# One transfer for the gate, value and down weights at the head of its queue, the small pack on the other queue

## The chip, the cores and the metric

The kernel runs on all 8 cores of one Trainium2 chip. Each core takes 2 of the 16 batch elements and works alone; nothing is exchanged. The metric is the device time of the slowest core, in microseconds (us).

## The reference

Each batch element is a 128 x 128 block x (128 positions, 128 features), and four layers follow each other on it, all steered by a conditioning vector of 32 values. Only the first is touched by the change; cut to what matters:

```python
# layer 0: a gated MLP with a ternary down projection, on x (B, 128, 128)
scale = cond @ norm_w.T + 1.0
h = x * (scale[:, None, :] * rsqrt(mean(x * x) + 1e-6))
val, gate = split(h @ up_w.T, 2)            # 512 each
h = val * gelu(gate)
y = act_quant(h) @ weight_quant(down_w).T   # weight_quant needs mean(abs(down_w))
x = y + x
# layer 1: attention block with 16 heads and an MLP, gates from cond and fside
# layer 2: layernorm with a tanh bias from cond
# layer 3: adapter whose two 128x128 matrices come from cond (1 MB of weights each, twice)
```

## The kernel before, in words

The program is written out by hand, engine by engine, with a semaphore for each hand-over; every engine runs its own list in order. All activations stay in SBUF. Loops run over b, the two batch elements of the core; the order of TensorE's list interleaves them.

**Queues.** SP issues the weights in this order (L217 to L229): small (32 x 386, the layer-0 norm, t1 and lin weights with cond), gateT, valT and downT (128 x 512 f32 each, 2 KB rows), wt2, wb, wdd in two halves, wc, wdu in two halves, wa. ACT issues x (128 x 256), cpk (the column vectors) and rows, and then loads its function table and goes to work (L637 to L643). Each transfer has a semaphore of its own.

**The start of the kernel.** TensorE (PE) first runs 7 warming matmuls (L358) without waiting. It then waits for small and multiplies norm_w with cond (L361, `scale0`), waits for x and transposes it (L366), runs three filling matmuls (`busy(3)`, L353), and comes to the two up projections of b = 0: `up(0, 1)`, the gate half, and `up(0, 0)`, the value half (L375). Each is one f32 matmul of 128 x 128 by 512, which the profile shows as two passes. `up` waits for `hT` (the transposed x times scale0, written by DVE at L784) and for its half of the weights. Meanwhile ACT squares x (L647), and POOL makes the reciprocal root from it (L253, L255). ACT's `gelu(0)` (L652) reads the gate half and scales by the root; DVE's `hidden(0)` (L791, tile `hid`) multiplies it with the value half; the largest value, the step and `hq` (L673) follow, which are then turned (L397) and multiplied with the ternary down weights (L404).

**The down weights.** In ACT's list behind `gelu(0)` the sum of the absolute down weights (L663, `down_abs`) waits for downT. PE adds it over the partitions (L388) ahead of `up(1, 1)`, and DVE makes the ternary weights `down16` from it (L828, L831). Behind the sum ACT has the first vectors of layer 1 (L668), which need cpk.

Of the kernel before, what the change touches and what calls it, by code (L numbers as in the profile page):

```python
# [26 lines left out]
P = 128  # L27
D = 128
FF = 512
NF = FF // D  # L30
# [36 lines left out]
def build_program(nc, t_in, out):  # L67
    ctx = ExitStack()
    with ctx:
        def sb(name, shape, dt=F32):  # L70
            return ctx.enter_context(nc.sbuf_tensor(name, shape, dt))
# [18 lines left out]
        small = sb("small", [CD, NSM])  # L90
        rows = sb("rows", [P, NR])
        rowb = sb("rowb", [P, 4 * D])
        wup = sb("wup", [P, 2 * FF])
        wdown = sb("wdown", [P, FF])
        down_abs = sb("down_abs", [P, FF])
        down_up = sb("down_up", [P, FF], F16)
        down16 = sb("down16", [P, NF, D], F16)
# [68 lines left out]
        dT = sb("dT", [P, S, P])  # L166
        fin = sb("fin", [P, S, D])

        names = """ld_cpk ld_small ld_x xT_done ld_gate ld_val ld_down ld_wt2 ld_wb ld_rows ld_wc ld_wa
            ld_wdd1 ld_wdd2 ld_wdu1 ld_wdu2 out_written  # L170
            const_ready rows_zero spread_done rowb_ready ones_ready eps_ready ident_ready ident16_ready pads_ready ones_pad_ready hl_zero hl_ready
            sel_part sel_ready scale0_done vec1_done scale0_ready hT_ready ms_ready mse_ready rinv_ready
# [11 lines left out]
        s = {n: ctx.enter_context(nc.semaphore(n)) for n in names}  # L184
# [8 lines left out]
        def bank(b, i, n=P, at=0):  # L193
            return pb[b][:, i, at:at + n]
# [19 lines left out]
        @block.sync  # L214
        def _(sp):

            sp.dma_start(small[:, :], t_in["small"]).then_inc(s["ld_small"], 16)  # L217
            sp.dma_start(wup[:, FF:2 * FF], t_in["gateT"]).then_inc(s["ld_gate"], 16)
            sp.dma_start(wup[:, 0:FF], t_in["valT"]).then_inc(s["ld_val"], 16)
            sp.dma_start(wdown[:, :], t_in["downT"]).then_inc(s["ld_down"], 16)  # L220
            sp.dma_start(wt2[:, :], t_in["wt2"]).then_inc(s["ld_wt2"], 16)
            sp.dma_start(wb[:, :], t_in["wb"]).then_inc(s["ld_wb"], 16)
            for n, (w, src) in enumerate(((wdd, "wdd"), (wdu, "wdu"))):
                for m in range(2):
                    steps = slice(m * GI // 2, (m + 1) * GI // 2)
                    sp.dma_start(w[:, steps], t_in[src][:, steps]).then_inc(s[("ld_wdd", "ld_wdu")[n] + str(m + 1)], 16)
                if n == 0:
                    sp.dma_start(wc[:, :], t_in["wc"]).then_inc(s["ld_wc"], 16)
            sp.dma_start(wa[:, :], t_in["wa"]).then_inc(s["ld_wa"], 16)  # L229

            for n in range(2):
                sp.wait_ge(s["turns_ready"], n + 1)
                for g in range(S):
                    sp.dma_start(w_own[HALF * g:HALF * (g + 1), n].rearrange("k b d -> k (b d)"), w_turns[:, n, g, :]
                                 ).then_inc(s[("wd_own", "wu_own")[n]], 16)
            for b in range(S):
                sp.wait_ge(s["fin_ready"], b + 1)
                sp.dma_start(out[b], fin[:, b, :]).then_inc(s["out_written"], 16)
            sp.wait_ge(s["out_written"], 16 * S)
# [109 lines left out]
        def _(pe):  # L349
# [21 lines left out]

            def up(b, j):
                pe.wait_ge(s["hT_ready"], b + 1)
                pe.wait_ge(s[("ld_val", "ld_gate")[j]], 16)
                pe.matmul(bank(b, j, FF), hT[:, b, :], wup[:, j * FF:(j + 1) * FF], start=True, stop=True  # L375
                          ).then_inc(s["u_done"], 1)

            up(0, 1)
            up(0, 0)

            pe.wait_ge(s["scale0_ready"], 1)
            for n, c0 in enumerate((S_T1, S_LIN)):
# [5 lines left out]
            pe.matmul(bank(1, BC, 1), ones[:, :], wmean[:, WM_SUM:WM_SUM + 1], start=True, stop=True  # L388
                      ).then_inc(s["dtot_done"], 1)
            up(1, 1)  # L390

            def turned_hidden(b):
# [241 lines left out]

        @block.scalar
        def _(act):
            act.dma_start(x[:, :, :], t_in["x"]).then_inc(s["ld_x"], 16)  # L637
            act.dma_start(cpk[:, :], t_in["cpk"]).then_inc(s["ld_cpk"], 16)
            act.wait_ge(s["rows_zero"], 1)
# [19 lines left out]

            gelu(0)  # L660

            act.wait_ge(s["ld_down"], 16)
            act.activation(down_abs[:, :], wdown[:, :], ACT.Abs, accum_out=wmean[:, WM_SUM:WM_SUM + 1]  # L663
                           ).then_inc(s["dsum_ready"], 1)

# [379 lines left out]
```

## Time and profile before

| | us |
|---|---|
| median of 3 runs | 50.08 (50.03 to 50.73) |
| the profiled execution | 50.19 |
| its span, slowest core (core 5) | 48.1 |
| spans of all cores | 46.5 to 48.1 |
| PE busy | 41.2 (86%) |
| DVE busy | 26.2 (54%) |
| ACT busy | 22.3 (46%) |
| POOL busy | 18.6 (39%) |
| bytes moved by DMA | 7.14 MB |

The span goes from the first to the last instruction of a core; the time of a run has about 2.1 us more around it. A landing time is counted from the start of the issue on the queue's engine until the semaphore of the transfer is complete. PE is the matmuls, PEld the weight loads of TensorE, SPq and ACTq what the two queues' sequencers issue. Times in the trace are us from the span's start of the core in question.

### The profile page before, as it was taken

The numbers are of one execution on the slowest core, as the hardware profiler recorded it, in microseconds if no ns is written. First come the engines' busy times: TensorE is split into PE (matmuls) and PEld (weight loads), VectorE is DVE, ScalarE is ACT, GpSimd is POOL, SyncE is SP. The second block draws the span as 40 slices with busy tenths as digits, with TensorE's granted clock in tenths as the row PEclk, the third lists the DMA queues.
The fourth block names the chain that finished last, engine by engine and source line by source line (L and its number), as shares of the span: only waits on it lengthen the run. The fifth ranks groups of instructions, "written<-read, shape, count | busy, mean of one in ns | idle before, by whom it ended". The sixth has DMA issues, their size and how long they took to land.

```text
span 48.1 us, 1194 instructions; the slowest of 8 cores (46.5 to 48.1 us)
## 1 busy us (share of the span) xinstructions
PE 41.2 (86%) x453; PEld 26.3 (55%) x453; DVE 26.2 (54%) x81; ACT 22.3 (46%) x50; POOL 18.6 (39%) x44
## 2 busy tenths in 40 slices
PE   3999487999798899959998899999999999987800
PEld 1326012834455764515896789567539499564700
DVE  2932300799389898999829930928744004630310
ACT  0096007625997580306509704993036539333300
POOL 3304890030060390064799478870440004091000
PEclk9999999999999999999999999999999999999999
DMA  0394899999999899999861000000000003000011
GB/s 0 86 280 19 262 281 365 296 317 300 314 361 255 333 351 328 348 334 293 314 225 27 0 0 14 0 0 14 0 0 0 0 7 89 20 0 0 0 55 55
DMA packets 2791, 7.14 MB, mean 149 GB/s; under 512 B 449, under 2 KB 1505, under 8 KB 2274
## 3 DMA queue, kind: packets, MB, share of 16 engines
q1 hardware_dynamic: 2496, 6.93, 47.4%
q10 hardware_dynamic: 290, 0.14, 1.3%
q8 instruction: 3, 0.05, 0.4%
q14 instruction: 2, 0.02, 0.1%
HBM read 6.68 MB, written 0.13 MB: 142 GB/s over the span
## 4 chain that ended last, share of the span: by engine, by line
PE 39%; DVE 12%; DMA 12%; issue 12%; ACT 10%; POOL 7%; SPq 2%; POOLq 0%; DVEq 0%
DMA wup<-valT_dram 12%; PE banks L492 7%; PE banks L423 6%; PE banks L471 4%; ACT probs L710 4%; POOL rstd L277 3%; DVE hid L791 3%; PE banks L430 3%; PE banks L509 2%; PE banks L375 2%; PE banks L520 2%; DVE xn L852 2%; PE banks L504 2%; POOL a_row L285 2%; PE banks L479 2%
## 5 line engine op out<-in xcount | busy, mean ns | idle before, releaser
L277 POOL TENSOR_TENSOR rstd<-mv,neghalf 128x1 f32<-128x1 f32 x6 | 3.3, 553 | 11.0 <-DVE mv L848 11.0
L873 DVE TENSOR_REDUCE nmax<-banks 128x4 f32<-128x512 f32 x8 | 5.1, 679 | 1.2 <-PE banks L457 1.1
L710 ACT ACTIVATE probs<-banks 128x1024 f32<-128x1024 f32 x4 | 4.0, 1023 | 3.6 <-PE banks L479 3.6
L375 PE MATMUL banks<-wup,hT 128*128 128x512 f32 x8 | 4.4, 628 | 1.1 <-DMA wup<-gateT_dram 0.6
L471 PE MATMUL banks<-qT,kTm 32*128 32x128 f32 x64 | 3.9, 284 | 0.1
L358 PE MATMUL banks<-const-bfloat16-1.0 128*128 128x512 bf16 x7 | 3.1, 627 | 0.8 <-PEq L1037 0.8
L471 PEld LDWEIGHTS banks<-qT,kTm 32*128 32x128 f32 x64 | 3.5, 185 | 0.5 <-ACT probs L710 0.3
L457 PE MATMUL banks<-kTm,qT 32*128 32x512 f32 x16 | 3.6, 635 | 0.0
L791 DVE SCALAR_TENSOR_TENSOR hid<-banks,rinv,gate 128x512 f32<-128x512 f32 x2 | 1.5, 750 | 3.5 <-PE banks L375 3.5
L895 DVE RECIPROCAL rden<-banks 128x128 f32<-128x128 f32 x2 | 1.9, 957 | 2.1 <-PE banks L492 2.1
L716 ACT ACTIVATE g2T<-banks,cpk 128x128 f32<-128x128 f32 x8 | 2.3, 368 | 1.5 <-PE banks L509 1.5
L843 DVE BATCH_NORM_STATS2 st<-banks 128x6 f32<-128x128 f32 x4 | 1.1, 280 | 3.4 <-PE banks L520 3.4
L306 POOL TENSOR_TENSOR wf_s<-wc,a_row 128x512 f32<-128x512 f32 x2 | 2.5, 1269 | 0.9 <-DVE mparts L885 0.9
L852 DVE TENSOR_SCALAR xn<-banks,mv,rstd 128x128 f32<-128x128 f32 x4 | 1.6, 410 | 2.2 <-POOL rstd L277 2.2
L492 PE MATMUL banks<-probs,ones_pad 128*32 128x128 f32 x64 | 2.6, 278 | 0.3 <-ACT probs L710 0.2
L652 ACT ACTIVATE gate<-banks,rinv 128x512 f32<-128x512 f32 x2 | 1.4, 684 | 2.8 <-PE banks L375 2.8
L430 PE MATMUL banks<-ident,xn 128*128 128x128 f32 x6 | 1.9, 310 | 0.8 <-DVE xn L852 0.7
L375 PEld LDWEIGHTS banks<-wup,hT 128*128 128x128 f32 x8 | 1.2, 189 | 2.4 <-issue 1.3
L266 POOL TENSOR_SCALAR z<-z 128x2 f32<-128x2 f32 x2 | 0.4, 191 | 5.3 <-ACT z L678 2.9
L285 POOL TENSOR_TENSOR a_row<-a_raw,rowb 128x256 f32<-128x256 f32 x2 | 1.5, 749 | 2.3 <-ACT a_raw L731 1.8
L492 PE MATMUL banks<-probs,v_pad 128*32 128x128 f32 x64 | 2.4, 274 | 0.0
L423 PE MATMUL banks<-wdu,hl 128*32 128x256 f32 x32 | 2.3, 388 | 0.0
(143 smaller groups left out, 96.9 us busy)
## 6 DMA issues: line engine op xcount, KB each, us to landing
wdd<-wdd_dram SPq DMA_DIRECT2D x2, 1024.0 KB, 11.8
wdu<-wdu_dram SPq DMA_DIRECT2D x2, 1024.0 KB, 17.4
wb<-wb_dram SPq DMA_DIRECT2D x1, 576.0 KB, 7.5
wc<-wc_dram SPq DMA_DIRECT2D x1, 576.0 KB, 13.9
wup<-gateT_dram SPq DMA_DIRECT2D x1, 256.0 KB, 4.6
wup<-valT_dram SPq DMA_DIRECT2D x1, 256.0 KB, 5.7
wdown<-downT_dram SPq DMA_DIRECT2D x1, 256.0 KB, 6.0
wa<-wa_dram SPq DMA_DIRECT2D x1, 256.0 KB, 18.5
```

The costliest lines, as they stand in the source:

```text
L277: pool.tensor_tensor(rstd[:, n, b:b + 1], mv[:, n, b, 1:2], neghalf[:, 0:1], ALU.pow).then_inc(s[f"rstd{k}_ready"], 1)
L358: pe.matmul(bank(0, BD, NC * P), one[:, 0:P], one, start=True, stop=True)
L375: pe.matmul(bank(b, j, FF), hT[:, b, :], wup[:, j * FF:(j + 1) * FF], start=True, stop=True).then_inc(s["u_done"], 1)
L423: mm = pe.matmul(dst[j * STRIP:(j + 1) * STRIP, :], hl[:, o:o + STRIP], w[:, i, j, :], start=(i == 0), stop=(i == GI - 1))
L430: pe.transpose(bank(b, i), xn[:, n, b, :], ident[:, :]).then_inc(s[done], 1)
L457: pe.matmul(bank(b, j, NC * P), qT[strip(j), b, :], kTm[strip(j), b].rearrange("p c k -> p (c k)"), start=True, stop=True).then_inc(s["s_d ...
L471: pe.matmul(bank(b, j, P, c * P), kTm[strip(j), b, c, :], qT[strip(j), b, :], start=(c == 0), stop=False)
L492: mm = pe.matmul(pb[b][c * STRIP:(c + 1) * STRIP, (BA, BB)[den], 0:P], w, probs[:, b, slot, c * P:(c + 1) * P], start=(slot == 0), stop=(s ...
L710: act.activation(probs[:, b, js, :], pb[b][:, js, :], ACT.Exp, scale=SM_SCALE).then_inc(s["probs_ready"], 1)
L791: dve.scalar_tensor_tensor(out=hid[:, b, :], in0=bank(b, BA, FF), scalar=rinv[:, b:b + 1], in1=gate[:, b, :], op0=ALU.mult, op1=ALU.mult). ...
L852: dve.tensor_scalar(xn[:, n, b, :], src, mv[:, n, b, 0:1], rstd[:, n, b:b + 1], ALU.subtract, ALU.mult).then_inc(s[f"xn{n + 1}_ready"], 1)
L873: dve.tensor_reduce(nmax[:, b, j], pb[b][:, j, :].rearrange("p (c k) -> p c k", k=P), AX_X, ALU.max, negate=True).then_inc(s["max_ready"], 1)
```

## The change

The tiles `wup` and `wdown` become parts of one tile `wmlp` of 1536 columns, and the host lays the three matrices side by side in one array of 6 KB rows (value, gate, down). One transfer brings all of it, the first on SP's queue. Both up matmuls and the sum over the down weights wait for its semaphore. The transfer of small goes from the head of SP's queue to the head of ACT's, ahead of x. Order and kind of the compute instructions stay.

```diff
--- before.py
+++ after.py
@@ -90,8 +90,8 @@
         small = sb("small", [CD, NSM])
         rows = sb("rows", [P, NR])
         rowb = sb("rowb", [P, 4 * D])
-        wup = sb("wup", [P, 2 * FF])
-        wdown = sb("wdown", [P, FF])
+        wmlp = sb("wmlp", [P, 3 * FF])
+        wup, wdown = wmlp[:, 0:2 * FF], wmlp[:, 2 * FF:3 * FF]
         down_abs = sb("down_abs", [P, FF])
         down_up = sb("down_up", [P, FF], F16)
         down16 = sb("down16", [P, NF, D], F16)
@@ -166,7 +166,7 @@
         dT = sb("dT", [P, S, P])
         fin = sb("fin", [P, S, D])
 
-        names = """ld_cpk ld_small ld_x xT_done ld_gate ld_val ld_down ld_wt2 ld_wb ld_rows ld_wc ld_wa
+        names = """ld_cpk ld_small ld_x xT_done ld_mlp ld_wt2 ld_wb ld_rows ld_wc ld_wa
             ld_wdd1 ld_wdd2 ld_wdu1 ld_wdu2 out_written
             const_ready rows_zero spread_done rowb_ready ones_ready eps_ready ident_ready ident16_ready pads_ready ones_pad_ready hl_zero hl_ready
             sel_part sel_ready scale0_done vec1_done scale0_ready hT_ready ms_ready mse_ready rinv_ready
@@ -214,10 +214,7 @@
         @block.sync
         def _(sp):
 
-            sp.dma_start(small[:, :], t_in["small"]).then_inc(s["ld_small"], 16)
-            sp.dma_start(wup[:, FF:2 * FF], t_in["gateT"]).then_inc(s["ld_gate"], 16)
-            sp.dma_start(wup[:, 0:FF], t_in["valT"]).then_inc(s["ld_val"], 16)
-            sp.dma_start(wdown[:, :], t_in["downT"]).then_inc(s["ld_down"], 16)
+            sp.dma_start(wmlp[:, :], t_in["mlpT"]).then_inc(s["ld_mlp"], 16)
             sp.dma_start(wt2[:, :], t_in["wt2"]).then_inc(s["ld_wt2"], 16)
             sp.dma_start(wb[:, :], t_in["wb"]).then_inc(s["ld_wb"], 16)
             for n, (w, src) in enumerate(((wdd, "wdd"), (wdu, "wdu"))):
@@ -371,7 +368,7 @@
 
             def up(b, j):
                 pe.wait_ge(s["hT_ready"], b + 1)
-                pe.wait_ge(s[("ld_val", "ld_gate")[j]], 16)
+                pe.wait_ge(s["ld_mlp"], 16)
                 pe.matmul(bank(b, j, FF), hT[:, b, :], wup[:, j * FF:(j + 1) * FF], start=True, stop=True
                           ).then_inc(s["u_done"], 1)
 
@@ -634,6 +631,7 @@
 
         @block.scalar
         def _(act):
+            act.dma_start(small[:, :], t_in["small"]).then_inc(s["ld_small"], 16)
             act.dma_start(x[:, :, :], t_in["x"]).then_inc(s["ld_x"], 16)
             act.dma_start(cpk[:, :], t_in["cpk"]).then_inc(s["ld_cpk"], 16)
             act.wait_ge(s["rows_zero"], 1)
@@ -659,7 +657,7 @@
 
             gelu(0)
 
-            act.wait_ge(s["ld_down"], 16)
+            act.wait_ge(s["ld_mlp"], 16)
             act.activation(down_abs[:, :], wdown[:, :], ACT.Abs, accum_out=wmean[:, WM_SUM:WM_SUM + 1]
                            ).then_inc(s["dsum_ready"], 1)
 
@@ -1008,9 +1006,8 @@
     W = {n: a["L1_cond_" + n] for n in ("W_t1", "W_t2", "W_c", "W_qkv", "W_o", "W_f1", "W_f2")}
 
     shared = {
-        "gateT": whole(a["L0_cond_up_w"][FF:].T),
-        "valT": whole(a["L0_cond_up_w"][:FF].T),
-        "downT": whole(a["L0_cond_down_w"].T.reshape(NF, D, D).transpose(1, 0, 2).reshape(D, FF)),
+        "mlpT": whole(np.concatenate([a["L0_cond_up_w"].T, a["L0_cond_down_w"].T.reshape(NF, D, D).transpose(1, 0, 2)
+                                      .reshape(D, FF)], 1)),
         "wt2": whole(W["W_t2"].T),
         "wb": whole(np.concatenate([W["W_c"].T, W["W_qkv"][0:2 * D].T, by_strip(W["W_qkv"][2 * D:].T)], 1)),
         "wc": whole(np.concatenate([by_strip(W["W_o"]).T, W["W_f1"].T,
```

## Rows read from the trace of the kernel before

**Rows 1.** Spans of the cores, and mean granted clock.

```profile
core 2: 46.5 us, clock 1.000
...
core 5: 48.1 us, clock 1.000
```

**Rows 2.** Chain that ended last, core 5: start us, length us, what.

```profile
1.63 5.75 DMA wup<-valT_dram
...
7.51 1.11 PE banks L375 x2
...
8.72 0.76 DVE hid L791
```

**Rows 3.** Timeline, core 5: start us, length us, engine, line, what, xcount, [idle before <-releaser].

```profile
0.72 0.42 ACTq L637 DMA_DIRECT2D x<-x_dram  x1
...
0.73 0.39 SPq L217 DMA_DIRECT2D small<-small_dram  x1
...
1.17 0.41 SPq L218 DMA_DIRECT2D wup<-gateT_dram  x1
...
2.29 1.28 ACT L643 ACT_TABLE_LOAD   x1 [2.29 <-DVE rows L761]
...
5.93 1.10 PE L375 MATMUL banks<-wup,hT 128*128 128x512 f32 x2 [0.62 <-DMA wup<-gateT_dram]
...
7.13 0.69 ACT L652 ACTIVATE gate<-banks,rinv 128x512 f32<-128x512 f32 x1 [2.76 <-PE banks L375]
...
8.14 0.63 ACT L663 ACTIVATE down_abs<-wdown 128x512 f32<-128x512 f32 x1 [0.33 <-DMA wdown<-downT_dram]
```

**Rows 4.** Timeline, core 2.

```profile
5.28 1.91 PE L375 MATMUL banks<-wup,hT 128*128 128x512 f32 x4
...
7.30 0.75 DVE L791 SCALAR_TENSOR_TENSOR hid<-banks,rinv,gate 128x512 f32<-128x512 f32 x1 [1.90 <-PE banks L375]
```

**Rows 5.** DMA issues, core 5: count, KB each, median us from issue to landing.

```profile
wup<-gateT_dram SPq DMA_DIRECT2D x1, 256.0 KB, 4.6
wup<-valT_dram SPq DMA_DIRECT2D x1, 256.0 KB, 5.7
wdown<-downT_dram SPq DMA_DIRECT2D x1, 256.0 KB, 6.0
...
x<-x_dram ACTq DMA_DIRECT2D x1, 128.0 KB, 2.7
...
small<-small_dram SPq DMA_DIRECT2D x1, 48.2 KB, 2.3
cpk<-cpk_dram ACTq DMA_DIRECT2D x1, 10.0 KB, 4.8
```

**Rows 6.** Short windows, core 5: length, busy us, PEclk, DMA share, GB/s.

```profile
3.20:3.50 0.30, 0.30 (x2) 0.00 (x0) 0.00 (x0) 0.30 (x1) 0.00 (x0) 1.00 1.58 341
4.10:4.40 0.30, 0.30 (x4) 0.28 (x4) 0.07 (x1) 0.27 (x2) 0.23 (x1) 1.00 0.62 14
5.00:5.30 0.30, 0.30 (x2) 0.00 (x0) 0.27 (x2) 0.00 (x0) 0.21 (x2) 1.00 0.90 332
```

**Rows 7.** DMA issues, core 7.

```profile
wup<-gateT_dram SPq DMA_DIRECT2D x1, 256.0 KB, 2.9
...
cpk<-cpk_dram ACTq DMA_DIRECT2D x1, 10.0 KB, 3.1
```

**Rows 8.** Timeline, core 1.

```profile
4.05 0.31 ACT L647 ACTIVATE xsq<-x 128x128 f32<-128x128 f32 x1 [0.27 <-DMA x<-x_dram]
...
5.06 1.05 PE L375 MATMUL banks<-wup,hT 128*128 128x512 f32 x2
```

**Rows 9.** DMA issues, core 2.

```profile
wup<-valT_dram SPq DMA_DIRECT2D x1, 256.0 KB, 3.9
```

**Rows 10.** Two bf16 matmul lines, core 5: ns min/median/max, first and last start.

```profile
L358 PE MATMUL banks<-const-bfloat16-1.0 x7: 586/634/634, 0.8 to 3.3; 128*128 128x512 bf16 x7
...
L353 PE MATMUL banks<-sel,identb x6: 379/379/379, 4.5 to 43.4; 128*128 128x512 bf16 x6
```

## The prediction, as written before the changed kernel was run

> **What bounds the kernel now.** I read the spans of the cores first (48.1 us on core 5, the slowest) [rows 1], then the chain of work that ended last, in order of time, because one transfer takes more of it than any other item. The chain says: core 5 waits 5.75 us, from issue to landing, for the value weights (valT); from there it runs through the value half's matmul (7.51) to `hid` at 8.72 (DVE, L791) and on [rows 2]. The timeline of the same core gives the order: small is issued at 0.73 and gateT at 1.17 on SP, x at 0.72 on ACT; the gate matmuls start at 5.93, the gelu at 7.13, the sum over the down weights at 8.14 [rows 3]. So the start of the kernel, up to `hid`, waits for weights, and the gate half is multiplied while the value half is still on its way.
>
> How much of the end hangs on that start? I call the start of `hid(0)` H. Core 5 has H = 8.72 and a span of 48.1, core 2 has H = 7.30 and 46.5 [rows 1, 2, 4]. The rest is 39.4 and 39.2 us; the other six cores fall between these. So each us of H is a us of span, and the forecast comes down to H on the slowest core.
>
> **The change, part by part.** Two landings set H afterwards: T, that of the joined 768 KB transfer, and X, that of x.
>
> *From T.* Both up matmuls now wait for all three weights. Before, they were spread over two landings; afterwards they run back to back behind one. Core 2 shows four matmul passes back to back in 1.91 us [rows 4]. The matmul starts 0.13 us after a landing (7.38 to 7.51, [rows 2] and the 5.93 of [rows 3] against 5.8), and `hid` follows the last pass by 0.11 (5.28 + 1.91 = 7.19, then 7.30 [rows 4]). So H = T + 0.13 + 1.91 + 0.11 = T + 2.15. The gelu needs only the first pair and takes 0.69 us [rows 3]: T + 0.13 + 1.05 + 0.1 + 0.69 is T + 1.97, hidden behind the second pair, with 0.2 to spare. H stays at 8.72 only if T is 6.57.
>
> *Where T falls.* What must arrive before T is what had to arrive before downT: 48 + 128 + 3 x 256 = 944 KB. On core 5 downT let the sum start at 8.14, so it landed at about 8.1 [rows 3, 5]. Three things come off. The big transfer is issued at 0.73, where gateT was at 1.17: at most 0.44. Rows of 6 KB instead of 2 KB, and one completion instead of three: no row prices this; between nothing and 0.5 I take 0.25. Against that stands the hole in the transfers: 341 GB/s at 3.2 to 3.5 us, 14 GB/s at 4.1 to 4.4, 332 GB/s at 5.0 [rows 6]. I found such a hole of about a us in all 8 cores, in two of them a us later and after half as many bytes again, so I read it as belonging to the memory and the time, not to the boundary between two transfers, and leave it in. T = 8.1 - 0.44 - 0.25 = 7.4. Its late bound is 8.1, nothing gained. Its early bound: core 7 had gateT, with small and x, at 1.17 + 2.9 = 4.07 [rows 7]; the 512 KB left, at 332 GB/s [rows 6], are 1.6 more, so 5.7, less 0.44 for the issue: 5.2.
>
> *Small moved ahead of x.* SP loses three issues of about 0.41 us. ACT gains one, so x is issued at about 1.17 instead of 0.72, and cpk, rows and the table load (at 2.29, 1.28 us [rows 3]) slip by 0.45 too: the table is in at 4.0, the squares of x and the reciprocal roots follow by 5.6, and the gelu needs them at T + 1.2 = 8.6. Hidden, unless T is under 4.4. Small landed at 3.0 [rows 3, 5] and is needed at about 3.9, when the seven warming matmuls end; cpk has to be there at 9.2; wt2 and wb are issued earlier than before and no wait for them is in the chain. All hidden.
>
> *x itself is not hidden.* Before, x was ahead of the weights: it landed at 0.72 + 2.7 = 3.4 [rows 3, 5]. Now it starts behind 768 KB in the other queue. What a transfer suffers beside another is shown by cpk: it is 10 KB, it is issued beside gateT, and it lands 0.2 us after it, on core 5 (4.8 to 4.6) and on core 7 (3.1 to 2.9) alike, and 0.1 to 0.2 after it on all 8 [rows 5, 7]. Both have 128 rows. So two transfers seem to take turns row by row, whatever the rows' size, and x with its 128 rows would land with the joined transfer. The Trainium skill has that rule (DMA: Bandwidth & Descriptors, Queues, rings and completion order): each DMA engine round-robins between the queues it has work for "at *packet* granularity"; the trace agrees, with those 0.2 us. By the rule x ends near T, and without it x would land at about 3.9. The bounds of X are therefore 3.9 (its old time plus the 0.45 of issue) and T + 0.2 = 7.6. The nearest row is cpk's, so I go near the late end; x may slip past some of the last weight rows, and I take X = 7.2.
>
> *From X.* Core 1 shows x as the last wait: squares start at 4.05 on its landing, the first up matmul at 5.06, behind the transposes and the three filling matmuls [rows 8]. So H = X + 1.0 + 1.91 + 0.11 = X + 3.0, and behind the late x are queued on PE both transposes, the fillers and all that follows. Break-even is X = 5.7.
>
> *The down weights.* The sum waits in ACT's order behind the gelu, so it starts no earlier than T + 2.0, 0.15 us ahead of `hid`. On core 2 it started together with `hid` and the rest was still 39.2. It costs nothing.
>
> **Sum.** H = max(7.4 + 2.15, 7.2 + 3.0) = 10.2. Against 8.72 that is 1.5 us more: span 49.6. The profiled execution took 50.19 us for a span of 48.1, so 51.7; the median of the runs shown, 50.08, is 0.1 below its own, so **51.6 us**.
>
> **Rivals.**
> *The weights alone are late; x slips through* because its rows are short. For it: x is served quickly today. Against it: cpk's rows are shorter still and waited. H = 9.55, 0.8 more: 50.9, up to 51.6 with T at 8.1.
>
> *Nothing much moves.* If T is 6.2 to 6.6 with x by 5.7, or if the hole goes but x takes turns (X = T = 5.2, H = 8.2, 0.5 less), the result is 49.6 to 50.1.
>
> *Faster: the hole belongs to the boundaries between transfers.* On six cores it begins near the end of gateT, and one transfer has no such boundary. Then T = 5.2, and with X at most 4.3, H = 7.35: 1.4 less, 48.7. It decides from T under 5.6 and X under 4.7 on every core. Against it: core 2 passed that boundary at full rate, its valT landing 3.9 us after issue and not 5.7, and had the hole a us later all the same [rows 5, 9]. The Trainium skill leans this way: its rules for kernel authors on the same page ask to coalesce many small transfers into one large one, and its fit on GpSimd's queue (about 2.0 us plus bytes over 436 GB/s, in Anatomy of one DMA) gives, as an estimate, 3.8 us for 768 KB, so T = 4.5. The trace disagrees as far as it goes: a 256 KB transfer took 4.6 us [rows 5], where that fit gives 2.6.
>
> *PE falls back to its slow level.* The granted clock reads 1.00, the 2.4 GHz level, throughout, yet the same 128x512 matmul took 634 ns in the warming run and 379 ns later [rows 10]. If PE idles from 4.5 to 7 waiting for x, the four up passes may run at the longer time: 4 x 0.255 = 1.0, with the three fillers 1.8. A wait of 0.62 us before 5.93 left two passes at 1.10 us [rows 3], the time they have elsewhere; no row shows what 2.5 us do. 52.6 to 53.4.
>
> **How the numbers follow.** Forecast (x and weights late, 50.9 to 52.4): 0.38. Weights alone late (50.6 to 51.6): 0.20. Nothing much moves (49.5 to 50.5): 0.19. Faster (48.7 to 49.1): 0.13. Slow PE: 0.10. A change under 2% is about what measurement can tell from none, so the lines are 49.1 and 51.1. Slower: 0.35 of the first, 0.08 of the second, 0.10 of the last, 0.53. Faster: 0.12. Same: 0.35. The range 49.5 to 52.6 leaves out the faster case and the upper half of the slow-PE case, under 2 in 10; the forecast's own range is 50.9 to 52.4.
>
> **What the profile after would show.** T: issue at 0.73 plus the landing time of mlpT, 6.7 expected; under 5.8 the step on T is wrong. X: x's landing time from an issue near 1.17, 6.0 expected against 2.7; if it stays under 3, the turns are wrong. H on the slowest core 10.2, and span less H still 39.2 to 39.4 on every core; if that rest moves, something later has changed that I count as hidden. The chain should begin with x, not with the weights. A low DMA rate around 4 us says whether the hole stayed. Up matmuls of 0.6 us or more per pass back to back would show the slow level.

## The result, and the profile after

The changed kernel takes 54.99 us (median of 5 runs, 54.38 to 55.49); the kernel before took 50.03 beside it. The ratio is 1.097, with a 95% interval of 1.092 to 1.101: it is slower by 5 us, where 1.5 us were forecast. The profiled execution took 54.99 us, with a span of 53.0. Some executions of any kernel run slower, with a lower granted clock on some cores; the ratios here leave them out, and where only one execution of a kernel was free of this, its fastest time is given beside the median.

Spans of the cores after, to be read against [rows 1]:

```profile
core 0: 50.8 us, clock 0.966
core 1: 53.0 us, clock 1.000
```

The chain of work that ended last on core 1, the slowest, in order of time (start us, length us, what), against [rows 2]:

```profile
1.17 7.05 DMA x<-x_dram
8.36 0.66 PE banks L363 x2
...
10.30 3.41 PE banks L372 x4
13.82 0.76 DVE hid L789
```

The chain now begins with x: 7.05 us from issue to landing, where 2.7 was the whole of it before [rows 5]. `hid(0)` starts at 13.82. From there to the end it is 53.0 - 13.82 = 39.2 us, as before. So the whole loss lies ahead of `hid(0)`. The timeline of core 1 over that stretch, against [rows 3, 4, 8]:

```profile
5.25 0.58 PE L358 MATMUL banks<-small 32*128 32x2 f32 x2 [1.35 <-DMA small<-small_dram]
8.36 0.66 PE L363 MATMUL banks<-ident,x 128*128 128x128 f32 x2 [2.53 <-DMA x<-x_dram]
...
8.82 1.49 PE L350 MATMUL banks<-sel,identb 128*128 128x512 bf16 x3
...
10.10 3.60 PE L372 MATMUL banks<-wmlp,hT 128*128 128x512 f32 x4
...
13.82 0.75 DVE L789 SCALAR_TENSOR_TENSOR hid<-banks,rinv,gate 128x512 f32<-128x512 f32 x1 [4.29 <-PE banks L372]
```

Between x and `hid` two things differ. x lands at 1.17 + 7.05 = 8.2, where it landed at 3.4 on core 5 and 4.0 on core 1 before, and PE does its work at about half speed: the three fillers take 1.49 us (0.81 on core 1 before), the four up passes 3.60 us (1.91 in [rows 4]). The transfers of core 1, and three of core 0, from issue to landing, against [rows 5] (`wt` is the tile wt2, as the profile leaves numbers out):

```profile
wmlp<-mlpT_dram SPq DMA_DIRECT2D x1, 768.0 KB, 6.6
wb<-wb_dram SPq DMA_DIRECT2D x1, 576.0 KB, 9.5
...
x<-x_dram ACTq DMA_DIRECT2D x1, 128.0 KB, 7.1
...
wt<-wt_dram SPq DMA_DIRECT2D x1, 64.0 KB, 6.7
small<-small_dram ACTq DMA_DIRECT2D x1, 48.2 KB, 4.5
cpk<-cpk_dram ACTq DMA_DIRECT2D x1, 10.0 KB, 9.8
```

```profile
wmlp<-mlpT_dram SPq DMA_DIRECT2D x1, 768.0 KB, 4.5
...
x<-x_dram ACTq DMA_DIRECT2D x1, 128.0 KB, 5.8
...
wt<-wt_dram SPq DMA_DIRECT2D x1, 64.0 KB, 5.5
```

The joined transfer, issued at 0.73, lands at 7.3 on core 1 and at 5.2 on core 0. x does not land with it but later, on core 0 by 1.7 us: it lands 0.3 and 0.4 us behind wt2, the second transfer of SP's queue, which has only 64 KB and was issued when x was; over all cores 0.2 to 0.8 us behind it. cpk, the third on ACT, lands 0.3 us behind wb, the third on SP, on core 1, and 0.2 to 1.8 over all cores.

What each queue moved on core 1 from 2.0 to 5.1 us (packets, MB, share of the DMA engines; q1 is SP's queue, q10 ACT's):

```profile
q1 hardware_dynamic: 144, 0.73, 81.0%
q10 hardware_dynamic: 48, 0.05, 10.0%
```

The 48 packets of ACT's queue are the 32 rows of small and 16 packets of 4 bytes; not one row of x has begun, while 117 of the 128 rows of the joined transfer have. On all 8 cores x's first row starts only after SP's first 4-byte packet (4.66 us on core 1, x at 5.13); each transfer shows 16 such packets behind its rows, so the first of them marks where the joined transfer begins to be through.

PE's clock, in three windows of core 0. The columns are length, busy time of PE, PEld, DVE, ACT and POOL, then granted clock, DMA share and GB/s:

```profile
5.00:7.00 2.00, 0.00 (x0) 0.00 (x0) 0.00 (x0) 0.03 (x1) 0.00 (x0) 0.97 0.91 235
7.00:8.80 1.80, 1.71 (x5) 1.07 (x6) 0.61 (x2) 0.67 (x4) 1.08 (x4) 0.50 1.00 306
8.80:11.40 2.60, 2.60 (x6) 0.90 (x4) 0.00 (x0) 0.72 (x2) 1.81 (x5) 0.71 0.95 284
```

PE runs nothing from 5 to 7 us, and the granted clock then reads 0.50, which is 1.2 GHz, over the transposes and fillers, and comes back during the up passes. On core 1 the column reads 1.00 over the same work although the passes take 3.60 us. That 1.00 is not a measurement: the column reads so wherever the trace holds no record of the clock yet, as over the warming matmuls of 586 to 634 ns [rows 10], and core 1's first record stands at 13.55 us. So there I go by the durations.

They say more than that. `scale0` takes 0.38 us at the fast level and 0.58 at the slow one. On core 1 it took 0.58 at 5.25, ahead of the wait for x. PE starts at the slow level (the warming matmuls take up to 634 ns each, and the same matmuls later on 382 ns, in the kernel with PE kept busy below). In the kernel before it rises on every core, at 3.56 to 6.07 us. In the changed kernel it rises and falls back on cores 0, 5 and 6, the three whose mean clock reads 0.966, and on the other five its first rise comes only at 9.70 to 13.55 us, during the up passes.

### The profile page after: what moved, and what is told of

It is laid out like the page before. It is cut to its first block, busy times and chain, and to the rows that moved or that the text cites. A ratio compares the mean times of both kernels' runs of the same rounds, so it can differ in the third digit from the quotient of the medians.

```text
span 53.0 us, 1192 instructions; the slowest of 8 cores (50.4 to 53.0 us)
## 1 busy us (share of the span) xinstructions
PE 43.5 (82%) x453; PEld 27.3 (52%) x453; DVE 26.2 (49%) x81; ACT 22.3 (42%) x50; POOL 18.6 (35%) x44
## 4 chain that ended last, share of the span: by engine, by line
PE 44%; DMA 13%; DVE 11%; issue 10%; ACT 9%; POOL 6%; ACTq 1%; POOLq 0%; DVEq 0%
DMA x<-x_dram 13%; PE banks L372 6%; PE banks L489 6%; PE banks L420 5%; PE banks L468 4%; ACT probs L708 4%; POOL rstd L274 3%; DVE hid L789 3%; PE banks L427 3%; PE banks L350 2%; PE banks L506 2%; PE banks L517 2%; DVE xn L850 2%; PE banks L501 2%; POOL a_row L282 1%
## 5 line engine op out<-in xcount | busy, mean ns | idle before, releaser
L372 PE MATMUL banks<-wmlp,hT 128*128 128x512 f32 x8 | 5.8, 842 | 0.0
L250 POOL TENSOR_SCALAR mse<-ms 128x1 f32<-128x1 f32 x2 | 0.5, 242 | 7.2 <-ACT xsq L645 7.2
L363 PE MATMUL banks<-ident,x 128*128 128x128 f32 x2 | 0.7, 434 | 2.5 <-DMA x<-x_dram 2.5
L372 PEld LDWEIGHTS banks<-wmlp,hT 128*128 128x128 f32 x8 | 2.0, 264 | 1.4 <-issue 1.0
L350 PE MATMUL banks<-sel,identb 128*128 128x512 bf16 x6 | 2.5, 506 | 0.0
```

What stands on the lines that cost most here:

```text
L350: pe.matmul(bank(b, i, NC * P), identb[:, :], sel[:, :, :].rearrange("p c k -> p (c k)"), start=True, stop=True)
```

## The experiments

**One swap on the kernel before.** Is it the bytes or the place in the queue that holds x back?

```diff
-            act.dma_start(x[:, :, :], t_in["x"]).then_inc(s["ld_x"], 16)
             act.dma_start(cpk[:, :], t_in["cpk"]).then_inc(s["ld_cpk"], 16)
+            act.dma_start(x[:, :, :], t_in["x"]).then_inc(s["ld_x"], 16)
```

> The kernel before with one swap: on ACT the 10 KB of cpk go ahead of x; small, gateT, valT, downT stay first on SP. Theory 1 (the n-th transfer of one queue is served with the n-th of the other, whatever their bytes): x, now second, lands with gateT, the second on SP, 0.1 to 0.4 us after it, 3.0 to 4.8 us after its own issue; run 50 to 51. Rival (x in the changed kernel was late because of bytes, 48 KB ahead on its queue and 768 KB beside it): 10 KB ahead cost only the 0.45 us of issue, x lands 2.3 to 3.3 us after issue as before, run 50.1.

It took 53.75 us, ratio 1.072 (1.062 to 1.082). Transfers of core 1:

```profile
wup<-gateT_dram SPq DMA_DIRECT2D x1, 256.0 KB, 6.6
...
x<-x_dram ACTq DMA_DIRECT2D x1, 128.0 KB, 6.8
...
cpk<-cpk_dram ACTq DMA_DIRECT2D x1, 10.0 KB, 2.4
```

10 KB ahead of x cost 3.7 us. x lands 0.2 us behind gateT, which was issued at the same time, and it does so on all 8 cores, by 0.1 to 0.2, from 4.2 (gateT 4.0) to 6.8 (gateT 6.6). cpk, now first, needs 1.9 to 2.4 us where it needed 3.1 to 4.8 as second. So it is not the bytes. The rule by place fits; but the second transfers of both queues are also issued within 0.03 us of each other, here and in every run below, so a rule by the moment of issue would fit as well, and no run separates the two. The cost was forecast too low: with x at 8.0 on core 1, PE had idled and its passes took 2.69 us there, and up to 3.62 on other cores. gateT suffers too, from 2.9 to 4.6 us before to 4.0 to 6.6.

**The second part of the change alone.** The three weight transfers stay.

```diff
-            sp.dma_start(small[:, :], t_in["small"]).then_inc(s["ld_small"], 16)
             sp.dma_start(wup[:, FF:2 * FF], t_in["gateT"]).then_inc(s["ld_gate"], 16)
...
+            act.dma_start(small[:, :], t_in["small"]).then_inc(s["ld_small"], 16)
             act.dma_start(x[:, :, :], t_in["x"]).then_inc(s["ld_x"], 16)
```

> Only the second part of the change: three weight transfers as before, small on ACT ahead of x. Theory 1 (a queue waits while the other queue's whole transfer in front is served): x lands behind gateT, 3.5 to 4.6 us after its issue at 1.17, at or just before the break-even of 5.7; run 49.9 to 51. Rival (turns go row by row): x passes beside the 2 KB rows and lands 2.7 to 3.3 us after issue. Rival (the second part alone is the loss): run over 53 us.

It took 53.91 us, ratio 1.073 (1.068 to 1.079). Core 0 and core 1:

```profile
wup<-gateT_dram SPq DMA_DIRECT2D x1, 256.0 KB, 3.3
wup<-valT_dram SPq DMA_DIRECT2D x1, 256.0 KB, 5.7
...
x<-x_dram ACTq DMA_DIRECT2D x1, 128.0 KB, 5.9
```

```profile
wup<-valT_dram SPq DMA_DIRECT2D x1, 256.0 KB, 3.9
...
x<-x_dram ACTq DMA_DIRECT2D x1, 128.0 KB, 4.1
```

x, second on ACT, lands 0.1 to 0.2 us behind valT, now second on SP, on all 8 cores, and not behind gateT as I had written. On cores 1, 2 and 7 x is in by 5.3, the four passes take 1.91 us and the spans are 47.5 to 47.6. Core 4 had x as early and yet slow passes (3.21). On cores 0, 3, 5 and 6 it is in at about 7, PE has idled 2.8 us on core 0, and the passes take 3.24 to 3.62. Core 4's slow level is not a fall after its wait of 0.76 us: its `scale0` had taken 0.58 us ahead of it, and no rise is on record before 9.59, where cores 1, 2 and 7 had risen by 3.71 to 4.15. The run was forecast at 49.9 to 51, and the rival of over 53 came true: this part alone brings 3.8 us, where both parts bring 5.

**The first part alone.** Small back at the head of SP, x first on ACT again, the weights joined.

```diff
+            sp.dma_start(small[:, :], t_in["small"]).then_inc(s["ld_small"], 16)
             sp.dma_start(wmlp[:, :], t_in["mlpT"]).then_inc(s["ld_mlp"], 16)
...
-            act.dma_start(small[:, :], t_in["small"]).then_inc(s["ld_small"], 16)
```

> The joined transfer stays, small goes back to the head of SP's queue and x to the head of ACT's. Theory 1 (the loss is x's lateness and what it does to PE, joining costs little): x lands about 2.7 us after issue as before, near 3.4, the joined weights at 5.2 to 7.8, hid(0) on the slowest core at landing + 2.15, so 9.5 to 10, run 50.5 to 51.5. Rival (the joining is itself the loss): x is early and the run still takes over 53 us.

The fastest of six runs took 54.82 us, the median is 55.99; I read it by its cores. x is back at 2.2 to 3.2 us from issue. The joined transfer, now issued at 1.17, needs 6.0 to 7.4. Core 6, the timeline and two windows (columns as above), and between them core 0, whose span is 50.9 and not 53.7:

```profile
8.74 3.75 PE L373 MATMUL banks<-wmlp,hT 128*128 128x512 f32 x4 [3.55 <-DMA wmlp<-mlpT_dram]
...
12.61 0.75 DVE L789 SCALAR_TENSOR_TENSOR hid<-banks,rinv,gate 128x512 f32<-128x512 f32 x1 [7.46 <-PE banks L373]
```

```profile
7.88 3.65 PE L373 MATMUL banks<-wmlp,hT 128*128 128x512 f32 x4 [2.40 <-DMA wmlp<-mlpT_dram]
```

```profile
5.50:8.50 3.00, 0.00 (x0) 0.00 (x0) 0.00 (x0) 0.00 (x0) 1.94 (x6) 0.77 0.92 275
8.70:12.50 3.80, 3.76 (x5) 1.25 (x5) 0.00 (x0) 1.30 (x3) 0.00 (x0) 0.50 1.01 321
```

PE does nothing from 5.5 to 8.5 while it waits for the weights, and the granted clock is 0.50 over the passes, which take 3.75 us. Here PE had risen on all 8 cores (its fillers, ahead of the wait, took 0.81 us on core 6), so this is a fall after idle time; only core 7, which waited least, 1.58 us, kept the fast level. The forecast of 51.5 at most was wrong for that. On cores 1, 4, 5 and 6 the slow level lasted into the next pair of up passes (2.05 us and not 1.10), and the rest behind `hid(0)` took 41.1 to 42.1 us. Alone the two parts bring 3.8 and 4.7 us, together 5: that fits a cause which either of them sets off, PE's slow level.

**The first part alone, with PE kept busy.**

```diff
-            busy(3)
+            busy(11)
```

> Small back at the head of SP as in small_back, and 11 filling matmuls instead of 3 ahead of the up matmuls, so that PE is busy until about 7.5. This leaves the joining alone, without PE's slow level. Theory 1: the up passes take 1.9 us together and hid(0) is the joined landing + 2.15, 9.3 to 10.7; run 51 to 52.3. Rival (the joined transfer costs more than its late landing): over 53.

It took 52.32 us, ratio 1.044 (1.034 to 1.054). Core 6, with the same landing of 7.4 us from issue as above:

```profile
4.81 2.54 PE L351 MATMUL banks<-sel,identb 128*128 128x512 bf16 x11
...
8.67 1.96 PE L373 MATMUL banks<-wmlp,hT 128*128 128x512 f32 x4 [1.33 <-DMA wmlp<-mlpT_dram]
...
10.74 0.75 DVE L789 SCALAR_TENSOR_TENSOR hid<-banks,rinv,gate 128x512 f32<-128x512 f32 x1 [5.20 <-PE banks L373]
```

The passes take 1.96 us, and `hid(0)` starts 1.87 us earlier, for eight matmuls whose results nobody uses. `hid(0)` is at 8.57 + 2.17. The rest behind `hid(0)` is 39.2 to 39.3 us again on all cores. What is left, 2.3 us against the kernel before (forecast 51 to 52.3, measured 52.32), is the price of one late landing for both halves, on the slowest core. On core 0 the fillers themselves held the passes back: the weights were in at 6.8, the passes started at 7.92.

**The changed kernel with PE kept busy.** It also gets three more warming matmuls (`WARM` 7 to 10).

```diff
                       ).then_inc(s["scale0_done"], 1)
+            for i in range(10):
+                pe.matmul(bank(0, BD, NC * P), one[:, 0:P], one, start=True, stop=True)
             pe.wait_ge(s["ident_ready"], 1)
             pe.wait_ge(s["ld_x"], 16)
```

> The changed kernel with 3 more warming matmuls ahead of the wait for small and 10 more (results unused) ahead of the wait for x, so that PE is busy while x is late. Theory 1 (2.5 us of the loss are PE's slow level after its idle time): the four up passes take 1.9 to 2.1 us and not 3.6, hid(0) = landing of x + 3.0 to 3.3, about 11.3 on the slowest core, run 52.2 to 53. Rival (the long passes come from the late landings or from the memory, not from PE's idleness): passes stay at 3.4 us or more, run 55 or above.

The fastest of four runs took 53.19 us (forecast 52.2 to 53), 1.8 less than the changed kernel; the median is 54.4. In the profiled execution seven cores have spans of 49.3 to 50.7, against 50.4 to 53.0 after; core 7 has 52.6, with 41.0 behind its `hid(0)`, for which I have no cause. Core 0:

```profile
8.41 0.41 PE L365 MATMUL banks<-ident,x 128*128 128x128 f32 x2 [0.72 <-DMA x<-x_dram]
...
9.30 1.91 PE L374 MATMUL banks<-wmlp,hT 128*128 128x512 f32 x4
...
11.33 0.75 DVE L791 SCALAR_TENSOR_TENSOR hid<-banks,rinv,gate 128x512 f32<-128x512 f32 x1 [1.90 <-PE banks L374]
```

x is as late as ever (7.1 us from issue), yet the passes take 1.91 us, on all 8 cores, and `hid(0)` starts 11.33 - 8.27 = 3.06 after x has landed, as [rows 8] had it. So 1.7 us of passes and 0.7 us of fillers on core 1 were the slow level, and PE's idleness makes it, by keeping PE from rising or by letting it fall.

**x first on ACT.** The places of small and x in the changed kernel are swapped.

```diff
+            act.dma_start(x[:, :, :], t_in["x"]).then_inc(s["ld_x"], 16)
             act.dma_start(small[:, :], t_in["small"]).then_inc(s["ld_small"], 16)
-            act.dma_start(x[:, :, :], t_in["x"]).then_inc(s["ld_x"], 16)
```

> The changed kernel with x ahead of small on ACT. Theory 1 (n-th with n-th): x, now first, lands where small landed in the changed kernel, 3.2 to 4.7 us after issue, and small, now second, lands with wt2, about 5.7 to 7.1 us after issue; PE, which waits for small before x, is then as late as before: run 54 to 55.5. Rival (short transfers pass early whichever place they have): small stays under 5 us, both are in by 5.5 on the slowest core, run 51 to 53.

It took 55.93 us, ratio 1.118 (1.110 to 1.125). Core 1:

```profile
wmlp<-mlpT_dram SPq DMA_DIRECT2D x1, 768.0 KB, 7.5
...
x<-x_dram ACTq DMA_DIRECT2D x1, 128.0 KB, 7.7
...
wt<-wt_dram SPq DMA_DIRECT2D x1, 64.0 KB, 7.7
small<-small_dram ACTq DMA_DIRECT2D x1, 48.2 KB, 7.5
```

Small, now second, lands with wt2, as forecast. The run is a little over its forecast of 54 to 55.5, and x does not land where small did. It comes 0.1 to 0.2 us behind the joined transfer on all 8 cores. What each queue moved on core 1 from 2.0 to 5.1 us, to be read against the same lines of the changed kernel:

```profile
q1 hardware_dynamic: 100, 0.57, 76.5%
q10 hardware_dynamic: 87, 0.09, 15.1%
```

Now 85 of x's 128 rows have begun by 5.1, beside 97 of the joined transfer's (4 of these before 2.0). Small has 32 rows, x has 128, as many as the joined transfer. That suggests two levels: the first on each queue are served side by side, and within such a pair they take turns row by row.

**The same two orders with 2 KB rows.** The joined transfer moves 384 rows of 2 KB; on the host the three matrices lie behind each other.

```diff
-            sp.dma_start(wmlp[:, :], t_in["mlpT"]).then_inc(s["ld_mlp"], 16)
+            sp.dma_start(wmlp[:, :].rearrange("p (k f) -> p k f", k=3), t_in["mlpT"].rearrange("k p f -> p k f")
+                         ).then_inc(s["ld_mlp"], 16)
```

With small first, as in the changed kernel:

> As the changed kernel, but the one transfer moves 384 rows of 2 KB instead of 128 of 6 KB. Theory 1 (whole transfers are served ahead of x, whatever their rows): x lands 5.6 to 7.1 us after issue as in the changed kernel, run 54 to 55.5. Rival (x takes turns row by row and suffers from the 6 KB rows): with 2 KB rows x has its 8 rows per engine through after a third of the transfer, lands under 4 us after issue, run 50.5 to 52.

55.44 us, ratio 1.105 (1.097 to 1.113). Core 0:

```profile
wmlp<-mlpT_dram SPq DMA_DIRECT2D x1, 768.0 KB, 7.2
...
x<-x_dram ACTq DMA_DIRECT2D x1, 128.0 KB, 7.2
...
wt<-wt_dram SPq DMA_DIRECT2D x1, 64.0 KB, 7.0
```

x still waits for the joined transfer and lands 0.2 us behind wt2 (0.2 to 0.9 over all cores). Shorter rows do not help a transfer in the second place. With x first:

> As x_first_act, but the joined transfer moves 384 rows of 2 KB. Theory 2 (the n-th transfers of the two queues are served side by side, and within such a pair row by row): x has 8 rows per DMA engine against 24, so it is through after a third of the joined transfer, 2.5 to 4 us after issue, and no longer 0.1 us behind the joined transfer as with 6 KB rows; small, second, still lands with wt2 at 5.5 us or more after issue, so the run stays at 54 to 56. Rival (a pair ends together, whatever the rows): x again lands with the joined transfer, 5 to 7.7 us after issue.

56.14 us, ratio 1.121 (1.115 to 1.126). Core 0:

```profile
wmlp<-mlpT_dram SPq DMA_DIRECT2D x1, 768.0 KB, 7.2
...
x<-x_dram ACTq DMA_DIRECT2D x1, 128.0 KB, 5.5
...
wt<-wt_dram SPq DMA_DIRECT2D x1, 64.0 KB, 7.3
small<-small_dram ACTq DMA_DIRECT2D x1, 48.2 KB, 7.1
```

Here x is in 1.7 us ahead of the joined transfer, and 1.0 to 2.0 ahead on the other cores, where with 6 KB rows it was behind it. The turns are confirmed in kind; their size is not: x needed 4.0 to 6.5 us, not 2.5 to 4. Small waited in second place and cost the run its time.

**Two kernels meant to use the rule.** Both keep small and x first, and PE busy with 8 fillers. The first joins only gate and value; the second puts valT second on ACT beside gateT. (The second with 3 fillers took 50.76 us at its fastest, 53.19 in the median of four; a core that idled 1.88 us before its up passes took 3.65 us for them.)

```diff
-            sp.dma_start(wup[:, FF:2 * FF], t_in["gateT"]).then_inc(s["ld_gate"], 16)
-            sp.dma_start(wup[:, 0:FF], t_in["valT"]).then_inc(s["ld_val"], 16)
+            sp.dma_start(wup[:, :], t_in["upT"]).then_inc(s["ld_gate"], 16)
```

> A milder joining on the kernel before: only gate and value weights in one transfer of 4 KB rows, second on SP behind small, x first on ACT, downT a transfer of its own, and 8 filling matmuls instead of 3 so that PE stays at its fast level. Theory 2: small and x land by 4, the joined pair at 5.5 to 7.3, hid(0) at landing + 2.15 = 7.7 to 9.4; run 49.2 to 50.8, within 2% of before. Rival (any joining of the two halves loses the overlap of the gate half): over 51.

51.45 us, ratio 1.027 (1.022 to 1.033); the rival was right. The joined pair of 512 KB needs 4.6 us on core 5 and 6.6 on core 0, and `hid(0)` on core 0 is at 9.93: the overlap of the gate half with the wait for the value half is gone.

```diff
-            sp.dma_start(wup[:, 0:FF], t_in["valT"]).then_inc(s["ld_val"], 16)
...
             act.dma_start(x[:, :, :], t_in["x"]).then_inc(s["ld_x"], 16)
+            act.dma_start(wup[:, 0:FF], t_in["valT"]).then_inc(s["ld_val"], 16)
```

> The kernel before with valT moved to ACT's queue right behind x, second there as gateT is second on SP. Theory 1 (n-th with n-th): gateT and valT land within 0.5 us of each other, at 5 to 6.5 us, hid(0) 2.15 us after the later, 7.2 to 8.7 on the slowest core instead of 8.7; run 48.8 to 50.1. Rival (the bytes set the landing): both land when valT landed before, 7.3, hid(0) at 9.4, run 50.8.

> val_on_act with 8 filling matmuls instead of 3. Theory 2: the up passes take 1.9 to 2.2 us together on all cores, hid(0) follows the later landing by 2.15; run 49.8 to 51. Rival (the slow passes there did not come from PE's idleness): some core with passes over 3 us, run over 52.

50.79 us with the 8 fillers, ratio 1.015 (1.009 to 1.021), so not clearly different from the kernel before at 2%. gateT and valT, in the same place of their queues, land within 0.6 us of each other on every core. That is the later end for both, and `hid(0)` is at 9.4 on the slowest core, not 7.2 to 8.7. The passes are at 1.88 to 1.96 us on all cores. The fillers cost something too: on core 5 both halves were in by 5.8 and the passes started at 7.18. No kernel here beats the one before.

## Why the prediction was wrong, point by point

*That H sets the span, and the rest is 39.2 to 39.4.* Right: 53.0 - 13.82 = 39.2, and core 0 has 50.8 - 11.56 = 39.2.

*T.* Right on the slowest core: 7.3 against 7.4. On four cores the joined transfer landed at 5.2 to 5.7, near the early bound of 5.2, so agreement to 0.1 us is in part luck. There the hole is not where I left it. Core 0 after, the same two stretches in which core 0 before moved 88 and 0 GB/s, and core 1 after in its own:

```profile
3.50:4.00 0.50, 0.26 (x1) 0.00 (x0) 0.00 (x0) 0.49 (x1) 0.00 (x0) 1.00 1.07 399
4.00:4.50 0.50, 0.15 (x2) 0.15 (x2) 0.00 (x0) 0.20 (x1) 0.00 (x0) 1.00 0.86 252
```

```profile
5.50:6.00 0.50, 0.34 (x2) 0.25 (x2) 0.13 (x1) 0.00 (x0) 0.00 (x0) 1.00 0.89 68
```

So the step that gave the hole to the memory and the time alone is doubtful. On core 0 it was not there, nor on cores 2, 5 and 6 (353 to 418 GB/s from 3.5 to 4.0); on core 1 it came at 5.5. No run here tells what makes it.

*The step that failed first: x takes turns with the joined transfer row by row, and lands at 7.2, at T + 0.2 at most.* The lateness was foreseen, the mechanism was not. I read cpk's landing 0.2 us behind gateT as turns of rows between x and whatever moves, because both have 128. What I missed is that both are second on their queues, and issued together. Moving small ahead of x made x second, and its rows began only when rows of the joined transfer ran out. On core 1 x landed at 8.2, on core 0 at 7.0 while the joined transfer was in at 5.2, so the late bound T + 0.2 was broken by 1.6 us. The single swap of cpk and x shows it without any other change. Whether it is the place or the moment of issue stays open. The Trainium skill (DMA: Bandwidth & Descriptors, Queues, rings and completion order) has a ring of its own for each queue on each DMA engine and a round-robin between them, a whole packet at a time, typically 9 to 17 descriptors. The runs agree with turns for the first transfers of the two queues, where x was behind by 0.1 to 0.2 us with 6 KB rows and ahead by 1.0 to 2.0 with 2 KB rows. A second transfer waits for the first of the other queue too, be that 128 rows or 384; whether turns of packets make it so, no run here shows.

*The step that failed second: H = X + 3.0, with the slow level of PE a rival of 0.10.* It was X + 5.6. The sum took PE to be at its fast level when x lands, as [rows 8] had it, and called the slow one a fall. On core 1 PE had never risen: it idled 1.35 us ahead of `scale0` and 2.53 us ahead of x. On cores 0, 5 and 6 it did fall. Its price was undersized as well: 1.8 us forecast for passes and fillers, and 1.7 + 0.7 for them alone on core 1. I priced a pass by the difference of 634 and 379 ns, the lengths of single bf16 matmuls [rows 10], 0.255 us. Such matmuls overlap, so what a row of them costs is the distance of their starts: seven slow ones take 3.15 us together, (3.15 - 0.63) / 6 = 0.42 apart, and ten fast ones of the same shape in the kernel with PE kept busy take 2.36, (2.36 - 0.38) / 9 = 0.22 apart. That factor is 1.9, not 1.7; and an f32 pass is longer than a bf16 matmul, so it loses more: four went from 1.91 to 3.60 us, 0.42 each. That the slow level would not come after short waits stood on a wait of 0.62 us; the waits here were up to six times as long. In the sum: 1.0 us from X and 2.6 us from this, together the 3.6 us by which H missed 10.2.

The Trainium skill (TensorE: Matmul & The Clock Gate, Part 1: The HAM clock gate) says that the clock has two levels, 1.2 and 2.4 GHz, that the lower one is the default and activity releases it, and that idleness brings it back. The trace agrees: warming matmuls of 634 ns at the start, a first rise at 3.56 to 6.07 us in the kernel before, and 0.50 on core 0 after idle time.

*The down weights, the table load, cpk, wt2 and wb hidden.* The rest behind `hid(0)` did not grow, so this held, although cpk landed at 11.4 on core 1.

*The rival of a faster kernel* (T at 5.2, x by 4.3) had its T on four cores, but x nowhere. The rival in which the weights alone are late and x slips through gave 50.9 to 51.6; the kernel nearest to it, the joined weights with x early and PE busy, took 52.3, its landing being later behind small.

## What to carry to other kernels

A transfer's place in its queue can matter more than its bytes: put what the first matmuls need first on both queues, and before moving even 10 KB ahead of it, ask what stands in the same place, and is issued at the same time, on the other queue. A landing that came later than PE's work lasted was paid twice here, once as a wait and once as slow matmuls after it; price both, or fill the wait with matmuls nobody reads, no longer than the wait. A granted clock of 1.00 ahead of the first record says nothing; compare durations of the same matmul. Joining transfers is no gain where the parts are used one after the other, since the first part then waits for the last.

## What was not expected of the hardware

The n-th transfer on SP's queue and the n-th on ACT's, issued together, land together: 0.1 to 0.2 us apart for the second places in 8 of 8 cores with cpk and x swapped (4.0 and 4.2 up to 6.6 and 6.8 us) and with small moved alone; behind a joined transfer less closely, x up to 0.8 us behind wt2 in the changed kernel and up to 1.4 in the one with PE kept busy. PE's level over the up passes is not told by the length of the wait alone; it also matters whether PE had risen before. With the second part alone, core 4 waited 0.76 us for x, had not risen before, and took 3.21 us for its four passes. With cpk and x swapped, core 5 waited 2.08 us and took 1.91: it had risen at 4.62 and stayed. With small back, core 7 waited 1.58 us and took 1.95, the other cores 2.08 to 3.55 us, with passes of 3.06 to 3.75, all after a rise. Why cores with the same work rise at different times, and why after waits of 2.08 us one stays and another falls, stays open. Keeping PE busy gave fast passes on all 8 cores in each of the four kernels in which it was tried.
